# Split-precision attention: value parts reordered, and the low part of the weights multiplies 66 of 98 columns

**Profiler page.** One profiled execution on the slowest core, in us unless ns is written; L12 is line 12 of the kernel. 1 busy time (PEld: TensorE's weight loads), 2 busy tenths in 40 slices (PEclk: granted clock), 3 DMA queues, 4 the chain that ended last, 5 costly groups with the idle time before them and its releaser, 6 DMA issues.

```text
span 1013.9 us, 18514 instructions
## 1 busy us (share of the span) xinstructions
PE 866.6 (85%) x6712; PEld 738.9 (73%) x6712; DVE 718.3 (71%) x1506; ACT 531.6 (52%) x887; POOL 394.1 (39%) x334
## 2 busy tenths in 40 slices
PE   1999799999999799999999999998769976569566
PEld 1788687887888688788888778886657764447454
DVE  7325577677767667767676776769982599896876
ACT  2333565756666466565666656657624573324322
POOL 4544243334324434433341523402603142457490
PEclk9989899999999999999999999999898997779897
DMA  6467566774865746577487485659313222214201
GB/s 208 165 168 197 136 167 165 169 180 112 193 152 127 193 107 167 144 175 174 113 211 175 116 209 123 167 120 242 107 42 104 63 82 84 81 69 124 81 0 42
DMA packets 69975, 138.32 MB, mean 136 GB/s; under 512 B 13184, under 2 KB 23424, under 8 KB 69632
## 3 DMA queue, kind: packets, MB, share of 16 engines
q1 hardware_dynamic: 69888, 137.17, 52.3%
HBM read 66.87 MB, written 3.15 MB: 69 GB/s over the span
## 4 chain that ended last, share of the span: by engine, by line
PE 60%; DVE 14%; issue 10%; POOL 8%; ACT 2%; DMA 2%; SPq 2%; POOLq 0%; ACTq 0%; DVEq 0%
PE ps L686 10%; PE ps L659 6%; PE ps L660 5%; PE ps L661 5%; PE ps L674 5%; PE ps L649 4%; PE ps L651 4%; PE ps L650 4%; POOL clo L488 4%; PE ps L701 4%; PE ps L702 3%; DVE chi L1063 2%; DVE ptlo L1168 2%; DMA craw<-in_ctxT 2%; DVE rt L1083 2%
## 5 line engine op out<-in xcount | busy, mean ns | idle before, releaser
L918 ACT CAST pthi<-ps 128x512 f16<-128x512 f32 x256 | 149.9, 586 | 237.2 <-PE ps L686 236.8
L488 POOL TENSOR_TENSOR clo<-craw,chi 128x512 fp32r<-128x512 f32 x128 | 168.6, 1346 | 207.5 <-DVE chi L1063 132.6
L686 PE MATMUL ps<-ident,sm 128*128 128x128 f32 x1024 | 159.1, 278 | 36.4 <-DVE ptlo L1168 35.9
L1168 DVE TENSOR_TENSOR ptlo<-ps,pthi 128x512 f16<-128x512 f32 x256 | 173.7, 682 | 20.9 <-ACT pthi L918 20.5
L686 PEld LDWEIGHTS ps<-ident,sm 128*128 128x128 f32 x1024 | 118.2, 142 | 59.1 <-DVE ptlo L1168 24.5
L659 PE MATMUL ps<-whi,chi 128*128 128x256 f32 x512 | 156.8, 306 | 3.6 <-POOL clo L488 2.5
L912 ACT ACTIVATE sm<-sm,nb 128x1024 f32<-128x1024 f32 x128 | 148.1, 1157 | 0.1
L660 PE MATMUL ps<-whi,clo 128*128 128x256 f32 x512 | 146.3, 286 | 0.0
L661 PE MATMUL ps<-wlo,chi 128*128 128x256 f32 x512 | 146.1, 285 | 0.0
L649 PE MATMUL ps<-chi,whi 128*128 128x512 f32 x256 | 110.9, 433 | 5.2 <-issue 3.6
L1137 DVE SCALAR_TENSOR_TENSOR kparts<-ps,b_k,kparts 128x512 fp32r<-128x512 f32 x64 | 48.0, 750 | 84.1 <-ACT kparts L865 84.1
(11 more groups left out here) (157 smaller groups left out, 1879.2 us busy)
## 6 DMA issues: line engine op xcount, KB each, us to landing
kst<-kparts SPq DMA_DIRECT2D x512, 128.0 KB, 2.6
craw<-in_ctxT SPq DMA_DIRECT2D x128, 256.0 KB, 4.7
raw<-in_fqT SPq DMA_DIRECT2D x6, 1024.0 KB, 5.3
dq_scale<-in_fsT SPq DMA_DIRECT2D x6, 1024.0 KB, 5.4
qst<-q_scratch SPq DMA_DIRECT2D x32, 128.0 KB, 3.8
x_sb<-in_x SPq DMA_DIRECT2D x2, 1024.0 KB, 7.5
q_scratch<-qparts SPq DMA_DIRECT2D x2, 1024.0 KB, 11.4
lora_raw<-in_f_la SPq DMA_DIRECT2D x24, 64.0 KB, 1.9
```

The source lines that it names most:

```text
L488: nc.gpsimd.tensor_tensor(clo[:, g % 2, k], craw[:, g % 2, k], chi[:, g % 2, k].bitcast(F32), ALU.subtract).then_inc(s_c_lo, 1)
L686: mm = nc.tensor.transpose(ps[:, 4 + n % TB, ksl(y)], sm[:, h % 2, ksl(4 * t + y)], ident[:])
L918: nc.scalar.copy(pthi[:, n % PTR], ps[:, 4 + n % TB].rearrange("p (y q) -> p y q", y=4)).then_inc(pt_hi, 1)
L1168: nc.vector.tensor_tensor(ptlo[:, n % PTR], ps[:, 4 + n % TB].rearrange("p (y q) -> p y q", y=4), pthi[:, n % PTR], ALU.subtract).then_inc ...
```

**Starting point.**

| | before |
|---|---|
| median of three runs | 1017.61 us (1017.54 to 1018.64) |
| profiled execution, its span | 1015.58 us, 1013.9 us |
| PE busy over the span | 866.6 us, 85% |
| DVE, ACT, POOL busy | 718.3, 531.6, 394.1 us |
| busy from 450 to 550 us: PE, DVE, ACT, POOL | 96.72, 72.25, 62.23, 32.79 us |
| L701 (high part), L702 (low part), 98 columns each | x1024, x1024; first at 110.9, last at 738.7 us |
| recurring low split of a chunk (L488), 5.49 us | at 218.33, 301.91, 390.61, 474.20 us |
| last 32 steps (no projections): DVE per step | 1.28 / 2 (L1157) + 0.68 (L1168) us |

**Computes.**

```python
qh = _split_heads(q @ Wq.T + bq)
kh = _split_heads(k @ Wk.T + bk)
vh = _split_heads(v @ Wv.T + bv)
attn = jnp.einsum('bhqc,bhkc->bhqk', qh, kh) * SCALE
attn = jnp.where(mask == 0, -jnp.inf, attn)
attn = jax.nn.softmax(attn, axis=-1)
out = jnp.einsum('bhqk,bhkc->bhqc', attn, vh)
...
x = x + _L0_xattn_ref(_layernorm(x, axis=-1), ctx_1024, ctx_1024, mask_1x1xSxS2_ik0, ...)
```

**Modification.** The 96 value columns of the cross-attention are stored as low, high, middle where they were high, middle, low; ScalarE, VectorE and GpSimd write and read the same shapes at other offsets. The matmul of the low part of the weights (L702) takes columns 32 to 97 (high, middle, ones), and no longer the low part of the values. The self-attention is as before.

```diff
+LOW, HIGH, MID = (slice(HD * n, HD * n + HD) for n in range(3))
...
-                nc.gpsimd.tensor_tensor(v[:, :, :, 2 * HD:3 * HD],
+                nc.gpsimd.tensor_tensor(v[:, :, :, LOW],
                                         rest[:, v_rank(m) % 2].rearrange("p (a h c) -> p a h c", a=2, c=HD),
-                                        v[:, :, :, HD:2 * HD], ALU.subtract).then_inc(v_low, 1)
+                                        v[:, :, :, MID], ALU.subtract).then_inc(v_low, 1)
...
-                acc = ps[:, 6 + h // 4, VW * (h % 4):VW * (h % 4) + VW]
+                at = VW * (h % 4)
+                acc, acc_lo = ps[:, 6 + h // 4, at:at + VW], ps[:, 6 + h // 4, at + HD:at + VW]
                 for y in range(4):
                     v = vh[i % 2][:, 4 * t + y, h, :]
                     nc.tensor.matmul(acc, pthi[:, n % PTR, y], v, start=(t == 0 and y == 0), stop=False)
-                    mm = nc.tensor.matmul(acc, ptlo[:, n % PTR, y], v, start=False, stop=(t == 3 and y == 3))
+                    mm = nc.tensor.matmul(acc_lo, ptlo[:, n % PTR, y], v[:, HD:VW], start=False, stop=(t == 3 and y == 3))
                 mm.then_inc(pv, 1)
```

More of the change, by code:

```diff
@@ L897, in large_part @@
                 else:
-                    nc.scalar.copy(vh[i % 2][:, 4 * c + 2 * t:4 * c + 2 * t + 2, :, 0:HD],
+                    nc.scalar.copy(vh[i % 2][:, 4 * c + 2 * t:4 * c + 2 * t + 2, :, HIGH],
                                    ps[:, 2 + m % 2].rearrange("p (a h c) -> p a h c", a=2, c=HD)).then_inc(kv_hi, 1)
@@ L904, in mid_part @@
                 act.wait_ge(kv_lo, m + 1)
-                nc.scalar.copy(vh[i % 2][:, 4 * c + 2 * t:4 * c + 2 * t + 2, :, HD:2 * HD],
+                nc.scalar.copy(vh[i % 2][:, 4 * c + 2 * t:4 * c + 2 * t + 2, :, MID],
                                rest[:, v_rank(m) % 2].rearrange("p (a h c) -> p a h c", a=2, c=HD)).then_inc(v_mid, 1)
@@ L1144, in rest_part @@
                                             bank.rearrange("p (a h c) -> p a h c", a=2, c=HD),
-                                            vh[i % 2][:, 4 * c + 2 * t:4 * c + 2 * t + 2, :, 0:HD],
+                                            vh[i % 2][:, 4 * c + 2 * t:4 * c + 2 * t + 2, :, HIGH],
                                             ALU.subtract).then_inc(kv_lo, 1)
```

**Effect.** Run time went down by 0.56%.

| | before | after |
|---|---|---|
| median (lowest to highest), 20 runs each | 1017.4 us (1014.68 to 1023.13) | 1013.12 us (1005.39 to 1017.66) |
| ratio of the two, 95% interval | | 0.9944 (0.9927 to 0.9961) |
| span of the profiled execution | 1013.9 us | 1007.4 us |
| starts of the first and last low matmul | 111.0, 738.7 us | 111.8, 732.2 us |

The kernel is faster by 0.56% (0.39 to 0.73%), by the ratio 5.7 us of 1017.4. A low matmul is one with the low part of the weights, a high matmul one with their high part. The profiled executions differ by 6.4 us (1015.58 and 1009.16 us), all of it in the cross-attention: behind the last weighted sum both need about 275 us.

What follows compares the result with a forecast made beforehand. TensorE was taken to bound the kernel from 111 to about 657 us; 7 x 32 x 0.83 = 186 steps x 56 ns = 10.4 us, less about 1 us for stalls, gave 1008.2 us, between 1004.0 and 1015.0.

Steps and rivals of the forecast that it cites:

- TensorE sets the pace, and columns are what its weighted sum costs: Cross-attention, 111 to about 657 us: TensorE busy 96.72 of 100 us; 98-column matmul 43.3 ns, 32 fewer columns save 14 ns.
- 56 ns for a step of four: Weighted sum: each of a step's four low matmuls saves 14 ns, together 56 ns, 14.5 us over 256 steps.
- The chain's stretches outside TensorE take 17% of the gain: Two stretches around context chunk splits, 13.8 us of each 84 us item: savings inside become waiting, 83% is left.
- The last item gives nothing: Last cross-attention item, no projections: VectorE needs 1.32 us a step, TensorE is not the limit, 32 steps gain nothing.
- About 1 us for growing stalls: Chunk loads: a faster TensorE meets them earlier, so stalls grow; about 1 us is taken off the gain.
- The rival: Weighted sum: two weight loads per matmul pair set the 43 ns, nothing is saved, time stays 1017.6 us; within 0.2%: 0.10.
- the floor between 29 and 43 ns: Weighted sum: a floor on matmul spacing somewhere between 29 and 43 ns would give only part of the 10.4 us.
- the deduction: Whole kernel: about 1 us taken off the 10.4 us sum for stalls that grow.

**Why the prediction was right in direction and time, and too high in the gain.**

The main cause of the outcome: behind the first three of the four low matmuls (those with the low part of the weights) of each step, the next matmul starts 14.2 ns sooner (43.3 to 29.2 ns from start to start, 32 columns fewer), and this carries the whole gain, 1.08 us of 83.58 in each undisturbed item of 32 steps. (An item is one of the eight rounds of the cross-attention.) With only these three narrowed an item took 82.49 us, as with the whole change (82.50); with only the fourth narrowed it took 83.63 us, as before. Forecast were 1008.2 us, 9.4 us less than before; the medians are 1013.12 against 1017.4 us, and by the ratio, 0.9944 (0.9927 to 0.9961), the kernel gained 5.7 us.

- **TensorE sets the pace, and columns are what its weighted sum costs: right for three of four.** The forecast took 14 ns for 32 columns from starts 43.3 ns apart, and 14.2 was measured. The Trainium skill's page "TensorE: Matmul & The Clock Gate", section "Back-to-back issue gap", gives columns / 2.4 + 2.5 ns for an isolated matmul at full clock, which is 43.3 ns for 98 columns and 30.0 for 66; the trace agrees with 43.3 and 29.2, though here every matmul has a weight load of its own, and for such a stream the section gives a wider spacing, which this trace doesn't show.
- **"56 ns for a step of four": the step that failed.** It took all four low matmuls for equal. The fourth is followed by float32 matmuls, transposes or scores. Their weight load starts when the fourth low matmul starts (414.59 us for both before the change, 412.65 after), and what follows goes by that load: from the start of the fourth low matmul to the second transpose it is 172 ns with 98 columns and 171 with 66, and to the first score matmul 28 ns with either. With only the fourth narrowed the second transpose comes after 172 ns as well, and with only the first three narrowed after 171. Of the 0.43 us an item that 30 of these matmuls were to bring (16 before scores, 14 before transposes, 14.2 ns each; the other two end the stalled steps) 0.02 us came. With the last pair reversed, so that a wide matmul stood in the hidden place, an item fell by another 0.38 us to 82.12.
- **The chain's stretches outside TensorE take 17% of the gain: sized too large.** Twice in an item TensorE stands still for 1.5 to 1.8 us until VectorE, busy with the split of the next context chunk, has written the low weights. These two waits do absorb what is saved just ahead of them, but the two steps that end in them took only 0.13 us of 1.79, 7%: their waits grew by 0.10 us, and the 0.03 us of their fourth low matmuls count for nothing. The 13.8 us of 84 that the chain spends outside TensorE (12.0, when the first stretch is ended where TensorE's wait ended, at 222.08 us) are not steps without gain; TensorE works through steps beside that chain, and only the steps that end in the wait lose theirs. As a sum, 13.8 of 84 leaves 84% and not 83, which is 0.1 us.
- **What was not foreseen:** high to low matmul grew by 0.12 us an item (46.0 to 47.0 ns each on average), and projection matmuls by 0.08 us. The first comes with narrowing the first three (0.12 us with them alone, nothing with the fourth alone); the second came with the fourth alone too (0.08 us), so it doesn't hang on the first three. What causes either wasn't found.
- **The last item gives nothing: borne out, as far as one trace of each kernel shows.** Before the change VectorE is busy there for 43.4 us of 46.2, TensorE for 37.3. In nearly all of its first 17 steps TensorE's steps are in turn some 54 ns shorter and 54 ns longer, so nothing is left. Its 31 steps from first to last transposes took 45.11 us where they took 46.16; but with only the fourth low matmul narrowed, which gains nothing elsewhere, they took 45.17, and in the other three experiments 45.51 to 45.68, so the 1.05 us can't be put down to the narrower matmuls.
- **About 1 us for growing stalls: the size was near by luck.** Seven items at 1.08 would be 7.6 us. The first gained only 0.48, as one step there took 0.77 us longer, and the third lost 0.26: TensorE stands still once for 3.6 us in it, before and after, with no releaser in the profile; while it stands the granted clock falls to its lower level, 1.2 GHz (at 351.38 us before, 348.38 after), and it stayed there longer after than before (mean granted clock from 340 to 370 us: 0.94 before, 0.89 after). These lose 1.9 us, the last item's 1.05 us come back on the other side, and the eight items together make 6.6 us; the profiled executions differ by 6.4.
- **The rival, that weight loads set the pace and the time stays: wrong for 98 to 66 columns.** Nor was there the floor between 29 and 43 ns that it left open. With 34 columns there is one: the next high matmul starts 26.8 ns behind a low one, and an item takes 82.12 us where columns alone would make 81.2. So the cut to 66 had nearly reached what a narrower matmul can give. Whether the weight loads set this floor or the matmuls themselves, no run shows. The Trainium skill's page "TensorE: Matmul & The Clock Gate", section "Back-to-back issue gap", names an issue floor of about 25 ns for up to 64 columns; the trace agrees to about 2 ns.

The sum, with an undisturbed item as measured: 7 items x 1.08 = 7.6 us, against 10.4 us before the deduction.

**What to carry to other kernels.**

Price a shorter matmul by the distance to the next start, and look at what the next one is: before a matmul whose float32 weights have yet to be loaded, fewer columns were worth nothing here, so the wide matmul of a group belongs last. Where a few narrow matmuls with f16 weights run back to back, columns paid down to the 26.8 ns of this trace and no further. A stretch of the chain outside an engine isn't lost time for that engine: count the steps that end in a wait.

**What the runs showed of the hardware that was not expected.**

A float32 weight load behind a matmul with f16 weights took its start from that matmul's start and not from its end: in the timeline of PEld after the change the load of the transposes starts at 412.65 us, with the last low matmul (412.65 us), and before it both start at 414.59 us.

```profile
412.61 0.10 PEld L704 LDWEIGHTS ps<-vh_odd,ptlo 128*128 128x128 f16 x1
412.65 0.31 PEld L687 LDWEIGHTS ps<-ident,sm 128*128 128x128 f32 x3
```

A low matmul with f16 weights of its own and 34 columns was followed by the next matmul after 26.8 ns on average, where 66 columns had 29.2 and 98 had 43.3: the pace stops following the columns somewhere between 66 and 34.
